# Residual rows stored directly to the output, and final scatters that add to them

**Profiler page.** One profiled execution on the slowest core, in us unless ns is written; L12 is line 12 of the kernel. 1 busy time (PEld: TensorE's weight loads), 2 busy tenths in 40 slices (PEclk: granted clock), 3 DMA queues, 4 the chain that ended last, 5 costly groups with the idle time before them and its releaser, 6 DMA issues.

```text
span 253.9 us, 4526 instructions
## 1 busy us (share of the span) xinstructions
PE 182.9 (72%) x1425; PEld 111.3 (44%) x1436; DVE 159.4 (63%) x404; ACT 116.2 (46%) x218; POOL 125.2 (49%) x227
## 2 busy tenths in 40 slices
PE   0667869696897877796696598698784520899970
PEld 0436225353454443452452354355232320888860
DVE  6577876586388787378789666677415165265640
ACT  0534315464255657362472465365462221367630
POOL 4534474050016336644886873734324023777774
PEclk9999999999599999799999979999797555699995
DMA  5465566768122024024044034020201010337110
GB/s 168 114 160 164 177 176 190 198 159 195 55 66 64 0 50 119 8 49 125 7 119 113 1 102 129 12 64 4 84 0 41 4 41 21 103 106 87 47 37 0
DMA packets 19123, 21.32 MB, mean 84 GB/s; under 512 B 3614, under 2 KB 16074, under 8 KB 18230
## 3 DMA queue, kind: packets, MB, share of 16 engines
q1 hardware_dynamic: 17372, 18.16, 26.0%
q0 software_dynamic: 1296, 2.50, 4.6%
q10 hardware_dynamic: 432, 0.36, 0.5%
HBM read 14.78 MB, written 6.55 MB: 84 GB/s over the span
## 4 chain that ended last, share of the span: by engine, by line
PE 30%; DMA 21%; DVE 16%; SPq 11%; issue 10%; POOL 7%; ACT 4%; POOLq 1%; DVEq 0%; ACTq 0%; another core or an unknown queue 0%
PE S L1213 9%; PE O L1213 8%; DMA q_rows<-PT 7%; DMA QA<-MTS 6%; PE MXX L1213 5%; SPq L389 4%; SPq L395 4%; PE MS L1213 4%; DVE NEGM L935 3%; DMA k_rows<-PT 3%; DMA X<-in_x 2%; DMA QA<-q_rows 2%; PE MS L1470 1%; SPq L380 1%; POOL out L712 1%
## 5 line engine op out<-in xcount | busy, mean ns | idle before, releaser
L935 DVE TENSOR_REDUCE NEGM<-MXX 128x2 f32<-128x512 f32 (+1 forms) x112 | 74.9, 687 | 29.6 <-PE MXX L1213 26.4
L842 ACT ACTIVATE EX<-S 128x1024 f32<-128x1024 f32 x64 | 58.5, 915 | 52.3 <-PE S L1213 52.1
L1213 PE MATMUL MXX<-KA,QA 96*128 96x256 bf16 (+1 forms) x256 | 48.9, 289 | 6.8 <-DVE NEGM L935 3.6
L1213 PE MATMUL S<-QA,KA 128*128 128x256 bf16 (+1 forms) x172 | 37.5, 325 | 11.4 <-DMA QA<-MTS 10.9
L1213 PEld LDWEIGHTS MXX<-KA,QA 96*128 96x128 bf16 x256 | 21.6, 105 | 28.0 <-DVE NEGM L935 12.7
L641 POOL TENSOR_SCALAR_AFFINE_SELECT EX<-EX 128x512 f32<-128x512 f32 x32 | 20.2, 641 | 12.7 <-ACT EX L842 12.7
L1213 PEld LDWEIGHTS S<-QA,KA 128*128 128x128 bf16 x176 | 17.5, 104 | 19.9 <-DMA QA<-MTS 12.8
L1213 PE MATMUL O<-EX,VA 128*32 128x256 f32 x256 | 21.9, 416 | 0.6 <-issue 0.3
L1213 PE MATMUL O<-EX,VB 128*32 128x256 f32 (+1 forms) x256 | 18.1, 357 | 4.2 <-POOL EX L641 3.7
L1213 PE MATMUL S<-HJ,KA 128*128 128x128 f32 x120 | 17.4, 293 | 0.0
L1027 DVE SCALAR_TENSOR_TENSOR AJ<-S,KA,SJ 128x128 f32<-128x128 f32 x30 | 9.1, 347 | 13.0 <-ACT SJ L790 13.0
(11 more groups left out here) (185 smaller groups left out, 325.0 us busy)
## 6 DMA issues: line engine op xcount, KB each, us to landing
QA<-q_rows SPq DMA_DIRECT2D x24, 192.0 KB
k_rows<-PT SPq DMA_DIRECT2D x12, 192.0 KB, 2.7
KA<-k_rows SPq DMA_DIRECT2D x12, 192.0 KB
W<-in_w SPq DMA_DIRECT2D x8, 258.0 KB, 3.0
q_rows<-PT SPq DMA_DIRECT2D x24, 64.0 KB, 2.7
W<-in_w SPq DMA_DIRECT2D x8, 128.0 KB, 2.9
h_rows<-HR SPq DMA_DIRECT2D x4, 256.0 KB, 2.1
k_rows<-PT SPq DMA_DIRECT2D x12, 48.0 KB, 2.4
```

The lines of the kernel that those rows point to most:

```text
L842: act.activation(EX[g % PRING][:, 0:w], S[g % 2][:, 0:w], ACT.Exp).then_inc(probs, 1)
L935: dve.tensor_reduce(out=NEGM[:, q, heads[0]:heads[-1] + 1], in_=MX[g % 2][:, 0:len(heads) * w].rearrange("p (h t) -> p h t", t=w), axis=AX ...
L1213: return nc.tensor.matmul(out_, lhsT, rhs, start=start, stop=stop, **kw)
```

**Starting point.**

| what | value |
|---|---|
| time, median of 3 runs | 257.1 us (256.87 to 259.06) |
| the profiled execution | 255.65 us, span 253.9 us |
| TensorE / VectorE / ScalarE / GpSimd busy | 182.9 / 159.4 / 116.2 / 125.2 us |
| GpSimd's software queue (q0) | 1296 packets, 2.50 MB |
| h_rows stores | 4, 256 KB each, landing in 2.1 us |

**Task.**

```python
x = x + out @ Wo + bo                          # residual rows, 1024 x 128
h2 = rmsnorm(x, ln2_w)                         # normalised rows
logits = h2 @ Wr + br
top1 = jnp.argmax(logits, axis=-1).reshape(-1) # one of 8 experts per token
xt = h2.reshape(-1, DIM)
u = jnp.einsum('td,edf->tef', xt, W1) + b1
u1, u2 = (u[..., :HID], u[..., HID:])
act = u1 * jax.nn.sigmoid(u2)
y_all = jnp.einsum('teh,ehd->ted', act, W2) + b2
y = jnp.take_along_axis(y_all, top1[:, None, None], axis=1)[:, 0, :]
return x + y.reshape(batch, seq, DIM)
```

**Change tried.** The stores are split: the normalised rows go to `h_rows`, which is now 128 wide, and the residual rows go straight to their place in the output. The gathers bring 512 B rows. VectorE copies the expert's result from PSUM to the SBUF tile and adds nothing. The scatters wait once for the residual stores, and write with an add (`compute_op`), so that the DMA adds the expert's rows to what stands in the output. The tiles keep their places in SBUF.

```diff
--- before.py
+++ after.py
@@ -151,7 +151,7 @@
         IDS = sb("IDS", [P, 3, ET])
         IDF = sb("IDF", [P, 2, ET])
         IDX = sb("IDX", [P, 2, ET], mybir.dt.uint32)
-        GR = KA[(2 * B - 1) % RING][:, :, :].rearrange("p h t -> p (h t)").bitcast(fp32).rearrange("p (n c) -> p n c", n=NT)
+        GR = KA[(2 * B - 1) % RING][:, :, :].rearrange("p h t -> p (h t)").bitcast(fp32).rearrange("p (n c) -> p n c", c=C)
         HJ = [sb(f"HJ{i}", [C, P]) for i in range(2)]
         WJ = [KA[(2 * B - 2) % RING][:, :, :].rearrange("p h t -> p (h t)").bitcast(fp32)[:, W1C * i:W1C * i + W1C]
               for i in range(WRING)]
@@ -261,6 +261,7 @@
         y_ps = sem("y_ps")
         done = sem("done")
         scattered = sem("scattered")
+        residual_out = sem("residual_out")
         block = ctx.enter_context(nc.Block())
 
 
@@ -336,7 +337,7 @@
         def rows_of(n, lo, hi):
 
             if n < NT:
-                return GR[:, n, lo:hi]
+                return GR[:, 2 * n:2 * n + 2, :].rearrange("p a c -> p (a c)")[:, lo:hi]
             j = n - NT
             return EX[j // 4][:, 2 * C * (j % 4) + lo:2 * C * (j % 4) + hi]
 
@@ -495,8 +496,9 @@
                 sp.wait_ge(h2, b + 1)
                 sp.wait_ge(rr, b + 1)
                 sp.dma_start(h_rows[T * b:T * b + T].rearrange("(t p) c -> p t c", p=P),
-                             HR[:, TT * b:TT * b + TT, :, :].rearrange("p t a c -> p t (a c)"))\
-                    .then_inc(h_stored[b], 16)
+                             HR[:, TT * b:TT * b + TT, 0, :]).then_inc(h_stored[b], 16)
+                sp.dma_start(out[T * b:T * b + T].rearrange("(t p) c -> p t c", p=P),
+                             HR[:, TT * b:TT * b + TT, 1, :]).then_inc(residual_out, 16)
             sp.wait_ge(scattered, 16 * ET)
 
         @block.gpsimd
@@ -702,15 +704,17 @@
                     for b in range(B):
                         pool.wait_ge(h_stored[b], 16)
                     for j in range(ET):
-                        pool.indirect_dma_start(rows_of(j, 0, 2 * C), None, h_rows,
+                        pool.indirect_dma_start(rows_of(j, 0, C), None, h_rows,
                                                 bass.IndirectOffsetOnAxis(IDX[:, 0, j:j + 1], 0))\
                             .then_inc(gathered[j], 16)
 
             pool.wait_ge(idx_out, 1)
+            pool.wait_ge(residual_out, 16 * B)
             for j in range(ET):
                 pool.wait_ge(done, j + 1)
                 pool.indirect_dma_start(out, bass.IndirectOffsetOnAxis(IDX[:, 1, j:j + 1], 0),
-                                        rows_of(j, C, 2 * C), None, bounds_check=B * T - 1, oob_is_err=False)\
+                                        rows_of(j, C, 2 * C), None, bounds_check=B * T - 1, oob_is_err=False,
+                                        compute_op=mybir.AluOpType.add)\
                     .then_inc(scattered, 16)
 
         @block.scalar
@@ -1031,7 +1035,7 @@
                 if has_tile(s - 1):
                     n = s - 1
                     dve.wait_ge(y_ps, n + 1)
-                    dve.tensor_tensor(rows_of(n, C, 2 * C), Y, rows_of(n, C, 2 * C), ALU.add).then_inc(done, 1)
+                    dve.tensor_copy(rows_of(n, C, 2 * C), Y).then_inc(done, 1)
 
             def ln1_stats(b):
                 t0 = TT * b
@@ -1581,7 +1585,7 @@
     q_rows = nc.dram_tensor("q_rows", [2 * B, NPART, H * HD, T], bf16, kind="Internal").ap()
     k_rows = nc.dram_tensor("k_rows", [B, NPART, NPART, H * HD, T], bf16, kind="Internal").ap()
     k2_rows = nc.dram_tensor("k2_rows", [B, NPART, NPART, G * HD, T], bf16, kind="Internal").ap()
-    h_rows = nc.dram_tensor("h_rows", [B * T, 2 * C], mybir.dt.float32, kind="Internal").ap()
+    h_rows = nc.dram_tensor("h_rows", [B * T, C], mybir.dt.float32, kind="Internal").ap()
     out = nc.dram_tensor("out_0", [B * T, C], mybir.dt.float32, kind="ExternalOutput").ap()
     transformer(nc, *aps, q_rows, k_rows, k2_rows, h_rows, out)
```

**Estimate beforehand.** The prediction took GpSimd's fifteen gathers and fifteen scatters to bound the part changed: 257.1 + 2.3 (adding issues) + 1.0 (last landing) = 260.4 us, range 256.6 to 267.

**Outcome.** Slower: a run takes 2.2% more time than it did.

The changed kernel takes 264.57 us (median of 10 runs, 262.45 to 269.21), the kernel before 258.77 us beside it (10 runs, 256.87 to 265.0): a ratio of 1.022, 95% interval 1.017 to 1.027. It is slower, though this comparison alone leaves open whether by more than 2%. Medians are of all executions and ratios of those near each kernel's fastest time, so that a ratio need not be the quotient of the two medians beside it. The profiled execution of the changed kernel took 269.5 us, with a span of 267.8 us; that of before 255.65 us and 253.9 us. These two executions lie 13.9 us apart, much more than the medians, so the traces have to be read by stage.

The account below looks back on a forecast made before the run.

Parts of the forecast that it names:

- GpSimd's issue bounds the tail: End of the kernel: first gather's start, thirty GpSimd issues without a hole, one landing of about 2.1 us, the program's closing.
- The slack behind it: VectorE at the last tile: finished at 244.60 us, 5.3 us before that tile's scatter is issued.
- Halving the gathers' bytes brings nothing: GpSimd gathers: bytes don't set the cost of an issue, so 512 B rows instead of 1 KB gain nothing.
- The way to a faster time: Gathers' issue hangs on bytes: a tenth less for fifteen, 1.4 us or more off, down to 253.5 us; faster by over 1%: 6%.
- The stores, the new wait and the copy are free: Residual stores done long before the first scatter at 231.81 us, so the wait is free; VectorE's copy is off the path.
- The price of an adding issue: GpSimd scatters: the add costs an estimated 0.15 us more for each of fifteen issues, 2.3 us.
- The idea behind it: GpSimd scatters: each row is read from the output as well as written, so there may be more descriptors to write.
- The dearer case: GpSimd scatters: a third descriptor makes an issue half as long again, 0.5 us times 15, giving 265 to 266 us.
- 1 us more for the last landing: Behind the last scatter: reading the output rows makes the last landing 1 us longer.

**Why the direction was right and the size too small.**

**The main cause.** GpSimd issues fifteen gathers and then fifteen scatters with no hole between them, and this series sets the end. The add makes a scatter's issue 1.555 us long instead of 0.982 us, and 15 times 0.573 us are 8.6 us. From the first gather to the end (the tail) the kernel takes 49.7 us instead of 41.05 us. With the add taken out of the changed kernel and all else left, this stretch was 41.08 us and the time 257.62 us, a ratio of 1.0045 to the kernel before (0.997 to 1.012); with the add alone put into the kernel before, it was 49.71 us and the time 268.9 us (a ratio of 1.039, 1.014 to 1.064).

**GpSimd's issue bounds the tail: right.** The prediction put the end at the first gather, thirty issues and a landing. The gaps between issues stayed at 0.30 us in every trace, and the end moved by what the issues grew.

**The slack behind it was misread.** The prediction said that VectorE had finished its last tile at 244.60 us, 5.3 us ahead of that tile's scatter. The row came from the chain of waits, which left VectorE for GpSimd there, and not from VectorE's last step. VectorE's own timeline of the kernel before ends with:

```profile
247.45 0.29 DVE L1034 TENSOR_TENSOR EX<-O,EX 128x128 f32<-128x128 f32 x1 [1.12 <-PE O L1213]
```

So the last tile was ready at 247.74 us and the slack was 2.15 us. It did no harm to the forecast, since the scatters grew; but a change that shortened the scatters alone could have gained about 2 us only, by these rows, before the last tile set the end. In the changed kernel the last tile is ready at 253.15 us and its scatter is issued at 263.20 us, 10 us later.

**Halving the gathers' bytes brings nothing: right.** A gather of 1 KB rows was busy for 0.946 us, one of 512 B rows for 0.944 us. The software queue moved 1.52 MB instead of 2.50 MB, and no issue became shorter by it. The way to a faster time that the prediction named, a tenth off each gather, did not happen.

**The stores, the new wait and the copy are free: right.** The wait was met about 24 us early; the copy takes 0.280 us where the add took 0.281 us; and all of these together, without the add in the scatter, left the time at a ratio of 1.0045 (0.997 to 1.012).

**The price of an adding issue: sized four times too small.** The prediction took 0.15 us for each, 2.3 us in all, and said that no row priced it. It measured 0.573 us each, 8.6 us in all. The idea behind it, more descriptors to write for each row, can explain the smaller part only, the one that grows with the slots of the tile that a scatter takes in (128 in the kernel, whether a token is in them or not). An adding scatter of 16 slots was still busy for 1.31 us, one of 128 slots for 1.57 us, and a plain one of 64 slots for 0.95 us. At 64 slots the add costs 0.48 us, and at 128 slots 0.56 us in the same trace, so a straight line between them puts about 0.4 us on the issue itself. The dearer case that it named, an issue half as long again and a time of 265 to 266 us, came nearest; 0.573 on 0.982 is 58%.

That the transfers break into more pieces shows in the packets of the software queue. The rows are those of the queue in the kernel before, the changed kernel, the change without the add, and the kernel before with the add:

```profile
q0 software_dynamic: 1296, 2.50, 4.6%
```

```profile
q0 software_dynamic: 2736, 1.52, 5.2%
```

```profile
q0 software_dynamic: 1056, 1.52, 3.4%
```

```profile
q0 software_dynamic: 2976, 2.51, 6.1%
```

The add brings 1680 packets more in either pair (2736 - 1056 and 2976 - 1296), 112 for a scatter. Two more runs had adding scatters of several sizes: one with 128 and 64 slots beside plain ones, one with 128, 32, 96 and 16 slots.

```profile
q0 software_dynamic: 1696, 1.47, 4.6%
```

```profile
q0 software_dynamic: 1888, 1.34, 4.4%
```

All these counts come out exactly if an adding scatter has one packet for each slot where a plain one has 16 in all, beside 16 more that both have: 1056 + 4 x 112 + 4 x 48 = 1696, and 1056 + 4 x 112 + 4 x 16 + 4 x 80 = 1888. By that the adding scatter of 16 slots has no packet more than a plain one, and it was still busy for 1.31 us. So the pieces aren't the greater part of the price.

Nor is it the rows that are read and added. With this input the last four of the fifteen scatters are of tiles without a token: all their packets are under 512 B, the size of a row. First the kernel before, then the changed one:

```profile
DMA packets 128, 0.00 MB, mean 0 GB/s; under 512 B 128, under 2 KB 128, under 8 KB 128
out<-EX,IDX POOLq DMA_INDIRECT x4, 2.1
```

```profile
DMA packets 576, 0.00 MB, mean 0 GB/s; under 512 B 576, under 2 KB 576, under 8 KB 576
out<-EX,IDX POOLq DMA_INDIRECT x4, 2.7
```

They too are busy for 0.98 us without the add and 1.55 to 1.56 us with it.

The Trainium skill, in "Collectives: The Full Stack", the section on the bandwidth ceiling, says of a ReduceScatter that its add needs two source reads and so two read descriptors for a chunk. The counts here do not show such a doubling: the packets of a scatter go from 32 to 144 (128 and 576 for four), and the profile counts 13.80 MB read from HBM in the changed kernel, with the add and without it. The Trainium skill, in "DMA: Bandwidth & Descriptors", section on the anatomy of a DMA on the gpsimd path, says "You can emit a lot of descriptors before the incremental cost shows up"; the trace agrees on the increment, in that eight times the slots make the adding issue 1.57 us instead of 1.31. Why turning the add on costs 0.4 us even with few slots, no run here shows.

**1 us more for the last landing: wrong.** The prediction expected the read of the output row to delay the end by that much. Behind the end of the last issue the span lasts 3.03 us before (253.90 - 250.87) and 3.05 us after (267.80 - 264.75). But the last scatter carries no row, so it can't show what a row costs: its landing, counted from the start of the issue, went from 2.1 to 2.7 us, which is the 0.573 us of the issue. Scatters that carry rows show more. Those of the tiles in KA, before and after:

```profile
out<-KA,IDX POOLq DMA_INDIRECT x8, 2.2
```

```profile
out<-KA,IDX POOLq DMA_INDIRECT x8, 3.2
```

That is 1.0 us, some 0.4 us beyond the longer issue. It was hidden behind the four empty scatters that follow: in the changed kernel the last scatter with rows is issued at 255.76 us, 7.4 us ahead of the last of all.

**The total.** The forecast was 260.4 us, 3.3 us above a base of 257.1 us; measured were 264.57 us, 5.8 us above the 258.77 us of the kernel before beside it. The base of three runs lay 1.7 us too low. The change itself was undersized by 2.5 us by that comparison, and by 5.4 us by the tail. That the time came within 4.2 us of the forecast is in part luck: two comparisons more of the same pair gave ratios of 1.030 and 1.050 where this one gave 1.022, and the 1 us for the landing, which did not come, made up for some of the issue's price. Between traces the beginning of the gathers moves by more than that, from 212.85 to 221.39 us in six traces, and nearly all of this spread is there before the first store of rows, up to which the kernels are the same. The granted clock up to the first gather does not order them: it was 0.83 in the changed kernel without the add, whose first gather came at 218.42 us, and 0.88 in the kernel before with the add alone, at 221.39 us. What moves that stretch stays open; no run was made for it.

**What to carry to other kernels.**

Where one engine issues a row of indirect DMAs back to back, as GpSimd does here, look at the issue before the byte: count the issues and their length before halving what they move. Here even the four scatters without a row took a full issue each. An option that makes each issue dearer, here an add in the DMA, is paid as many times as there are issues, while the VectorE add that it replaces was off the path and cost 0.28 us, as much as the copy in its place. When total times scatter by several us, measure the stage between two events that the change encloses; here that repeated within 0.1 us.

**What was not expected of the hardware.**

- An indirect scatter with the add is busy on GpSimd for 1.555 us at 128 slots against 0.982 us without it, and at 16 slots still for 1.31 us. Four scatters whose slots were all empty took as long as full ones.
- With the add the software queue's packets grew by 112 for each scatter of 128 slots, and the counts fit one packet for each slot in place of 16 for the whole scatter.
- A gather of 128 rows takes 0.946 us to issue with 1 KB rows and 0.944 us with 512 B rows.
- The landing of the scatters with rows in KA went from 2.2 to 3.2 us with the add, 0.4 us more than the issue grew; behind the last issue, whose scatter has no row, 3.03 us became 3.05 us.
- The first gather began at 212.85 to 221.39 us in six traces, where the first store of rows had begun at 181.54 to 190.21 us, and up to that store the kernels are the same; the stretch behind the first gather kept within 0.1 us for each kind of scatter.
